# Ring loads issued by ScalarE, two staging places for split chunks, six chunks normalised in the setup

### What does this kernel compute?

```python
def reference(x, WQ, WK, WV, w_int8, weight_scale, bias):   # x: 16 x 2048 x 1024 f32
    h = layernorm(x)                                        # over the last axis
    q = einsum('bse,ke->bsk', h, WQ)
    k = einsum('bse,ke->bsk', h, WK)
    v = einsum('bse,ve->bsv', h, WV)
    scores = einsum('bsk,btk->bst', q, k) * 1024 ** -0.5
    attn = softmax(where(tril(scores) == 0, -inf, scores))
    x = x + layernorm(einsum('bst,btv->bsv', attn, v))
    y = layernorm(x)
    y = y * rsqrt(mean(y * y) + 1e-6)
    scale = 127 / clip(max(abs(y)), 1e-5)                   # per row
    y_q = clip(round(y * scale), -128, 127) / scale
    return x + layernorm(einsum('bsd,od->bso', y_q, w_int8 * weight_scale) + bias)
```

### What was edited?

- Ring loads: SyncE issues only the first four of each sequence (for the first sequence in the setup, for the second at the end of attention). Each later one is issued by ScalarE, four items ahead: for a key block right behind the copy of that unit, for value blocks behind the fourth column group of the product.
- Odd chunks below 8 are split into a second place, ln_odd, which is the memory of the two tmp buffers; a chunk's split then waits for the transpose of the chunk before the last one. Chunks from 9 on wait as before.
- Six chunks instead of four are normalised in the setup; chunks 6 and 7 of the first sequence are normalised under key units 1 and 3. Value-weight steps 1, 2, 3 move from key units 1, 4, 7 to 0, 3, 6, and step 0 from setup block 10 to 12.
- The GpSimd sums t1 to t4 rotate through the three tf buffers and no longer begin with a wait for the copy of the first home; their high parts are taken from key unit 8 on, three sums earlier than before. The wait for the sums in front of the first value product moves from ScalarE to the transposes of chunks 8 and up.

```diff
@@ -89,7 +89,7 @@
             return k1.enter_context(nc.sbuf_tensor(nm, shp, dt)).ap()
         xin = [a1(f"xin{i}", [128, E], F32) for i in range(2)]
         ln = a1("ln", [128, 2 * E])
-        tmp = [a1(f"tmp{i}", [128, 512], F32) for i in range(2)]
+        tmps = a1("tmp", [128, 2, 512], F32)
         ring = [a1(f"ring{i}", [128, 2 * E]) for i in range(4)]
         tf = a1("tf", [128, 3, 512], F32)
...
@@ -105,6 +105,8 @@
         dd = a2("dd", [128, E], F32)
         yy = a2("yy", [128, E], F32)
     ident_f = tf[:, 0, 0:128]
+    tmp = [tmps[:, 0], tmps[:, 1]]
+    ln_odd = tmps.rearrange("p a c -> p (a c)").bitcast(BF16)
...
@@ -126,7 +128,7 @@
         return flat(v[:, 12 + m % 2]).bitcast(F32) if up(s, m) else xin[m % 2]
     def ln_buf(s, m):
-        t = flat(v[:, 14 + m % 2]) if up(s, m) else ln
+        t = flat(v[:, 14 + m % 2]) if up(s, m) else ln_odd if m < 8 and m % 2 else ln
         return t.rearrange("p (h a c) -> p h a c", h=2, a=2)
...
@@ -264,22 +266,22 @@
         return len(pieces(i)) if i < NCH else 0
-    NORM_AT = {7: 0, 9: 1, 11: 2, 13: 3}
-    WV_AT, WV_KG = {10: 0}, {1: 1, 4: 2, 7: 3}
-    STAT_AT = {0: 5, 2: 6, 3: 7, 8: 8, 12: 9}
-    HIGH_AT = {0: 4, 1: 5, 3: 6, 4: 7, 9: 8, 13: 9}
+    NORM_AT = {7: 0, 8: 1, 10: 2, 11: 3, 13: 4, 14: 5}
+    WV_AT, WV_KG = {12: 0}, {0: 1, 3: 2, 6: 3}
+    STAT_AT = [{0: 6, 2: 7, 8: 8, 12: 9}, {0: 5, 2: 6, 3: 7, 8: 8, 12: 9}]
+    HIGH_AT = [{1: 6, 3: 7, 9: 8, 13: 9}, {0: 4, 1: 5, 3: 6, 4: 7, 9: 8, 13: 9}]
     CHUNK_UNDER = {k: 10 + k for k in range(6)}
-    SUMS_AT = {9: [0], 10: [1, 2], 11: [3], 12: [4, 5], 13: [6], 14: [7], 15: [8]}
-    SUMS_UNDER = {0: [9], 1: [10], 2: [11], 3: [12, 13, 14, 15]}
+    SUMS_AT = {8: [0, 1, 2], 9: [3], 10: [4], 11: [5, 6], 12: [7], 13: [8, 9], 14: [10], 15: [11]}
+    SUMS_UNDER = {(0, 0): 12, (0, 1): 13, (0, 3): 14, (1, 0): 15}
     def sums_at(G, w):
...
@@ -381,6 +383,15 @@
         else:
             wait_full(eng, "KG", s, G, 1 if G else a, b)
+    def load_item(eng, n):
+        if items[n][0] == "KG":
+            out, src = ring[n % 4], h_d[items[n][4]]
+        else:
+            _, _, _, k, r = items[n]
+            out = ring[n % 4].rearrange("p (j c) -> p j c", j=2)
+            src = wvs_d[W_OPS.index(PROD[k][0]), 2 * r:2 * r + 2].rearrange("j p c -> p j c")
+        eng.dma_start(out=out, in_=src).then_inc(ring_in[n % 4], 16)
     def wait_lo(eng, s, m):
...
     def wait_ln_read(eng, s, m):
-        if up(s, m):
-            if m >= 2:
-                wait_lt(eng, s, m - 2)
-        elif m > (4 if s else 0):
+        if m > 8:
             wait_lt(eng, s, m - 1)
+        elif m >= 2 and not (s and m in (4, 5)):
+            wait_lt(eng, s, m - 2)
     def wait_pt(eng, u):
...
@@ -441,28 +451,13 @@
             c = ORD[m]
             ld(x_buf(s, m), x_d[s, c * 128:(c + 1) * 128, :], x_in[n % 2])
-        fed = [0]
-        def feed(kind, s, G, a, b):
-            while fed[0] <= item[kind, s, G, a, b]:
-                n = fed[0]
-                if s and items[n][1] == s and n - item["KG", s, 0, 0, H_UP] < 4:
-                    wait_full(SY, "AV", s - 1, NCH - 1, 1)
-                elif n >= 4:
-                    wait_used(SY, n - 4)
-                if items[n][0] == "KG":
-                    if n < EC:
-                        SY.wait_ge(hs_out[items[n][4] // 4], 16)
-                    ld(ring[n % 4], h_d[items[n][4]], ring_in[n % 4])
-                else:
-                    _, _, _, k, r = items[n]
-                    if n == item["V", 0, 0, 0, 0]:
-                        SY.wait_ge(vs_out, 16 * 4)
-                    o = W_OPS.index(PROD[k][0])
-                    ld(ring[n % 4].rearrange("p (j c) -> p j c", j=2),
-                       wvs_d[o, 2 * r:2 * r + 2].rearrange("j p c -> p j c"), ring_in[n % 4])
-                fed[0] += 1
+        def load_ring(n):
+            s = items[n][1]
+            if s:
+                wait_full(SY, "AV", s - 1, NCH - 1, 1)
+            else:
+                SY.wait_ge(hs_out[items[n][4] // 4], 16)
+            load_item(SY, n)
         def load_h_up(e, s):
...
@@ -478,6 +473,9 @@
             wait_lo(SY, s, m)
             if m == 4 and s == 0:
                 wait_full(SY, "H", 15)
+            if m >= 8 and (h == 0 if s else m in (9, 11)):
+                x = c if s else m - 9
+                SY.wait_ge(g_t, sums_before(s, 0) + 4 * x + 4)
             if m == 8:
                 SY.wait_ge(v_cp, s + 1)
...
@@ -560,17 +558,24 @@
         load_x(0, 2)
         transpose(0, 1)
         load_x(0, 3)
+        transpose(0, 2)
+        load_x(0, 4)
+        transpose(0, 3)
+        load_x(0, 5)
+        spill_wv(0)
+        stage_wv(1)
         spill_h(0)
         spill(0, 0)
-        spill_wv(0)
-        stage_wv(1)
-        transpose(0, 2)
-        load_x(0, 4)
         spill(0, 1)
-        transpose(0, 3)
-        load_x(0, 5)
+        transpose(0, 4)
+        load_x(0, 6)
         spill(0, 2)
         spill(0, 3)
+        transpose(0, 5)
+        load_x(0, 7)
+        spill(0, 4)
+        for n in range(4):
+            load_ring(n)
         spill_h(1)
         def prepare(s, m):
...
@@ -583,39 +588,19 @@
         for s in range(NSEQ):
-            for w, (h, e) in enumerate(kg_units(0)):
-                if w < N_TAIL and s:
-                    continue
-                if w + 3 < 2 * EC:
-                    if ("KG", s, 0, *kg_units(0)[w + 3]) in item:
-                        feed("KG", s, 0, *kg_units(0)[w + 3])
-                else:
-                    feed("V", s, 0, 0, min(1, w + 3 - 2 * EC))
+            for w in range(N_TAIL if s else 0, 2 * EC):
                 if s and w == N_TAIL:
                     prepare(s, 4)
                     prepare(s, 5)
-                if w in HIGH_AT:
-                    prepare(s, HIGH_AT[w])
+                if w in HIGH_AT[min(s, 1)]:
+                    prepare(s, HIGH_AT[min(s, 1)][w])
                 if s == 0 and w in WV_KG:
                     spill_wv(WV_KG[w])
                     if WV_KG[w] < 3:
                         stage_wv(WV_KG[w] + 1)
-            for k in range(7):
-                if k < 6:
-                    feed("V", s, 0, k + 1, 1)
-                else:
-                    feed("KG", s, 1, 0, 1)
-                if k in CHUNK_UNDER:
-                    prepare(s, CHUNK_UNDER[k])
-                else:
-                    spill(s, NCH - 1)
-            for e in range(EC):
-                if e + 2 < EC:
-                    feed("KG", s, 1, 0, e + 2)
-                else:
-                    feed("V", s, 1, 0, e + 2 - EC)
-            for k in range(6):
-                feed("V", s, 1, k + 1, 1)
+            for k in CHUNK_UNDER:
+                prepare(s, CHUNK_UNDER[k])
+            spill(s, NCH - 1)
             load_q(s, 0)
             load_q(s, 1)
...
@@ -645,7 +630,8 @@
                     transpose(s + 1, 3)
                     spill(s + 1, 2)
                 if nxt and i == NCH:
-                    feed("KG", s + 1, 0, 0, 6)
+                    for e in range(H_UP, EC):
+                        load_ring(item["KG", s + 1, 0, 0, e])
                 if n_pieces(i + 1) > 1:
                     if i:
...
@@ -706,22 +692,25 @@
             m = 8 + 2 * c if g else c
             wait_lt(GP, s, m)
             wait_lt(GP, s, m + 1 if g else 4 + c)
-            if g == 0:
-                GP.wait_ge(v_cp, s + 1)
+            b12, b22 = b_op(g, "B12", c), b_op(g, "B22", c)
+            b11, b21 = [xt(s, m)[:, i] for i in range(2)]
+            t1, t2, t3, t4 = [tf[:, (n + q) % 3] for q in range(4)]
+            if n:
+                GP.wait_ge(v_tl, n - 1)
+            GP.tensor_tensor(t1, b12[:, 0], b11[:, 0], ALU.subtract)
+            then(GP.tensor_tensor(t2, b12[:, 1], b11[:, 1], ALU.subtract))
+            GP.tensor_tensor(t1, t1, t2, ALU.add).then_inc(g_t, 1)
+            GP.wait_ge(g_t, n + 1)
+            then(GP.tensor_tensor(t2, b22[:, 0], t1, ALU.subtract))
+            GP.tensor_tensor(t2, t2, b22[:, 1], ALU.add).then_inc(g_t, 1)
+            GP.wait_ge(g_t, n + 2)
             if n:
                 GP.wait_ge(v_tl, n)
-            b11, b21, b12, b22 = [b_op(g, x, c) for x in ("B11", "B21", "B12", "B22")]
-            then(GP.tensor_tensor(tf[:, 0:2], b12, b11, ALU.subtract))
-            GP.tensor_tensor(tf[:, 0], tf[:, 0], tf[:, 1], ALU.add).then_inc(g_t, 1)
-            GP.wait_ge(g_t, n + 1)
-            then(GP.tensor_tensor(tf[:, 1], b22[:, 0], tf[:, 0], ALU.subtract))
-            GP.tensor_tensor(tf[:, 1], tf[:, 1], b22[:, 1], ALU.add).then_inc(g_t, 1)
-            GP.wait_ge(g_t, n + 2)
-            then(GP.tensor_tensor(tf[:, 2], tf[:, 1], b11[:, 0], ALU.subtract))
-            GP.tensor_tensor(tf[:, 2], tf[:, 2], b11[:, 1], ALU.subtract).then_inc(g_t, 1)
+            then(GP.tensor_tensor(t3, t2, b11[:, 0], ALU.subtract))
+            GP.tensor_tensor(t3, t3, b11[:, 1], ALU.subtract).then_inc(g_t, 1)
```

(62 more changed lines are left out.)

### What did one profiled run look like?

How to read it: one execution, slowest core, us unless ns; L and a number is a source line. 1 busy time by engine, 2 the same in 40 slices (tenths; PEclk the granted TensorE clock), 3 DMA queues, 4 the chain that set the end, 5 groups by cost and what they waited for, 6 DMA issues and landing times.

```text
span 1708.8 us, 21770 instructions; the slowest of 8 cores (1697.9 to 1708.8 us)
## 1 busy us (share of the span) xinstructions
PE 1556.4 (91%) x7360; PEld 716.1 (42%) x7360; DVE 817.3 (48%) x1604; ACT 439.1 (26%) x814; POOL 338.4 (20%) x267
## 2 busy tenths in 40 slices
PE   7966586999999999999998787999999999999993
PEld 3422232444444444444433332444444444444441
DVE  4434334422233656665685444422133556656565
ACT  4433234322211212122232333422221111212111
POOL 0111453042010111101121254034010011111011
PEclk9988798999999999999999898999999999999996
DMA  7597846611343332434485656711235233444332
GB/s 213 139 232 205 205 134 177 185 51 60 111 139 96 73 99 85 112 82 116 131 194 162 196 160 142 212 66 50 99 124 124 69 88 99 95 110 91 81 85 62
DMA packets 226556, 211.65 MB, mean 124 GB/s; under 512 B 176528, under 2 KB 176528, under 8 KB 226448
## 3 DMA queue, kind: packets, MB, share of 16 engines
q1 hardware_dynamic: 217376, 177.24, 39.7%
q0 software_dynamic: 9072, 33.03, 6.2%
HBM read 122.16 MB, written 45.09 MB: 98 GB/s over the span
## 4 chain that ended last, share of the span: by engine, by line
PE 68%; DMA 8%; DVE 8%; issue 5%; ACT 5%; POOL 3%; SPq 2%; DVEq 0%; ACTq 0%; POOLq 0%
PE ps L845 7%; PE ps L847 7%; PE ps L846 7%; PE ps L868 6%; PE ps L867 6%; PE ps L866 6%; PE ps L880 5%; PE ps L804 4%; PE ps L805 4%; PE ps L806 4%; PE ps L826 4%; PE ps L828 4%; PE ps L830 4%; DMA ring<-h_s 2%; DMA vst<-wv 2%
## 5 line engine op out<-in xcount | busy, mean ns | idle before, releaser
L846 PE MATMUL ps<-kg,qb 128*128 128x512 bf16 (+3 forms) x640 | 219.2, 347 | 0.0
L845 PE MATMUL ps<-kg,qb 128*128 128x512 bf16 (+3 forms) x640 | 219.2, 347 | 0.0
L847 PE MATMUL ps<-kg,qb 128*128 128x512 bf16 (+3 forms) x640 | 218.9, 347 | 0.0
L749 POOL TENSOR_TENSOR yy<-xc,yy 128x1024 f32<-128x1024 f32 x31 | 72.7, 2345 | 676.6 <-ACT yy L1030 676.6
L866 PE MATMUL ps<-v,pt 128*128 128x512 bf16 x544 | 206.2, 379 | 0.1
L867 PE MATMUL ps<-v,pt 128*128 128x512 bf16 x544 | 206.2, 379 | 0.0
L868 PE MATMUL ps<-v,pt 128*128 128x512 bf16 x544 | 206.2, 379 | 0.0
L880 PE MATMUL ps<-wfb,qt 128*128 128x512 bf16 x512 | 124.5, 400 | 31.7 <-DMA qt<-qn 31.5
L826 PE MATMUL ps<-ring,v 128*128 128x512 bf16 x256 | 100.9, 394 | 35.7 <-DMA ring<-wv_s 35.7
L1158 DVE TENSOR_TENSOR kg<-ps,kg 128x512 bf16<-128x512 f32 x64 | 43.9, 690 | 176.0 <-ACT kg L970 175.9
L936 ACT ACTIVATE stc<-stc,c 128x1 f32<-128x1 f32 x96 | 28.2, 294 | 386.7 <-DVE stc L1244 208.7
(11 more groups left out here) (162 smaller groups left out, 2738.2 us busy)
## 6 DMA issues: line engine op xcount, KB each, us to landing
ring<-wv_s SPq DMA_DIRECT2D x56, 512.0 KB, 4.7
ring<-h_s SPq DMA_DIRECT2D x36, 512.0 KB, 5.8
qb<-q_s SPq DMA_DIRECT2D x32, 512.0 KB, 4.4
xc<-x POOLq DMA_DIRECT2D x32, 512.0 KB, 4.6
out<-yy POOLq DMA_DIRECT2D x31, 512.0 KB, 5.2
xin<-x SPq DMA_DIRECT2D x28, 512.0 KB, 5.1
wv_s<-vso SPq DMA_DIRECT2D x4, 1792.0 KB, 12.5
q_s<-ko SPq DMA_DIRECT2D x12, 512.0 KB, 6.7
```

The costliest lines, as they stand in the source:

```text
L749: GP.tensor_tensor(yy, xc[i % 2], yy, ALU.add).then_inc(g_o, 1)
L845: T.matmul(ps[:, 0:w], qh, kh, start=(j == 0), stop=False)
L846: T.matmul(ps[:, 0:w], qh, kl, start=False, stop=False)
L847: t = T.matmul(ps[:, 0:w], ql, kh, start=False, stop=(j == EC - 1 and k + 1 < len(ws)))
```

### How fast was the old version?

| what | us |
|---|---|
| median of 3 runs | 1710.49 |
| the profiled execution's own time | 1710.05 |
| span of its slowest core | 1708.8 |
| TensorE matmuls busy | 1556.4 (91%) |
| VectorE, ScalarE, GpSimd busy | 817.3, 439.1, 338.4 |
| TensorE busy in 80 to 120, 120 to 160, 160 to 200 us | 26.80, 34.33, 15.76 |
| TensorE busy in 200 to 240, 240 to 280, 280 to 320 us | 31.30, 32.41, 33.04 |
| TensorE busy in 880 to 920, 920 to 960, 960 to 1000 us | 34.86, 26.30, 38.57 |
| TensorE busy in 1000 to 1040, 1040 to 1080 us | 32.96, 30.02 |

### What happened to the run time?

Change in run time: -1.2%.

| | median, us | ratio to before, 95% interval |
|---|---|---|
| before | 1736.23 of four runs (1710.49 of the first three) | |
| after | 1689.47 | 0.9876 [0.9834, 0.9918] |

The fastest of the four runs was 1706.74 us before and 1687.70 us after; the ratio leaves disturbed runs out (in one run of the changed kernel, 1937.13 us, the granted clock of one die was 0.80 to 0.81) and is the figure to use: 1.2% faster, some 21 us. I had forecast 1660 us, 50 us faster, with a range of 1635 to 1690 us. The span of the profiled execution fell from 1708.8 to 1686.7 us.

A forecast was written before the change was run, and what follows sets the result against it. TensorE was taken as starved by DMA issue order, not bandwidth or evictions. First sequence 20 + 5.6 + 7 + 12 = 45 us, second 20, so 65 off 1710; less 15 held back, 50 gained: 1660 us, range 1635 to 1690.

The forecast's parts named there:

- The first key unit: First sequence's first unit, 13.2 us wait for a 14.25 us transpose to leave ln: second place removes it, 7 us gained.
- The wait of 29.9 us at key unit 8: First sequence: ring load behind SyncE's order; preloading four blocks leaves only chunk 7's transpose, 20 of 29.9 us gained.
- The value blocks, 12 of 18.7 us: First sequence's ring waits for value blocks: 12 of 18.7 us go, as ScalarE's stream has no transposes to wait behind.
- that reserve: Whole kernel: 15 us held back for new waits, of ScalarE on GpSimd's earlier sums and of transfers pulled closer together.
- The second sequence, 20 of 30.7 us: Second sequence's ring-load waits, 17.0 + 13.7 us: 20 of 30.7 us gained, since only late value blocks can still stall.
- The other side: Rival: same bytes packed shorter keep transposes slow, TensorE waits for chunks 4 to 7; 1685 us; within 2%, chance 0.28.

### Why was the prediction right in direction and wrong in size?

**The main cause of the measured outcome.** The change gains 21 us (ratio 0.9876), and it keeps all of that without the new way of issuing the ring loads: with SyncE issuing them again and all else kept, the kernel took 1686.79 us (0.9871). The second staging place is not needed either (1681.96 us without it, 0.9844). What is left, the new order of the setup, of the value-weight steps and of the sums, gives the gain. The transposes of chunks 0 to 3 now go out ahead of the spills of H and of the value weights, so TensorE starts its first key unit 13.9 us earlier; when the first sequence's scores begin it is 13.3 us ahead. That these are the same microseconds is not shown, since the lead is gone in between, at the first value product. The rest, about 10 us, comes in the second sequence, whose value products for G = 0 take 81.3 us in place of 98.3 us. What caps the gain is the chain of the value-weight steps in the first sequence: step 2 (which holds chunk 7), step 3, the copies and the sums. With the work of steps 1 to 3 left out the kernel took 1641.13 us, 44 to 48 us less than the changed kernel.

The ring part is not worthless: put alone into the kernel before, it gave 1695.75 us (0.9950). It gives nothing on top of the rest; as the traces have it, that is because both end at the same gate, the first value product, and the rest of the change holds that gate. How, stands below under the value blocks.

**The first key unit.** Of the 13.2 us that TensorE waited in front of the first key unit I had put 7 down as gained, by the second staging place. The size was too small, 13.9 us came off, and the reason was wrong: with one staging place the first unit starts within 0.3 us of the same time. The 14.25 us for the transpose of chunk 2 were time behind some 6 MB issued in the 12 us ahead of it in SyncE's queue. That transpose also goes out 8 us earlier now, since chunk 2 is normalised earlier in the setup; how much of the 13.9 us each gave was not measured.

**The wait of 29.9 us at key unit 8: the step that failed.** I had the ring load out of the way, chunk 7's transpose landing near 170 or, with value-weight step 2 moved one unit earlier, near 160 us, and counted 20 us. Three things were wrong. First, step 2 did not come earlier: its load now goes out behind four preloaded ring blocks and half of H, 4 MB, and chunk 7's transpose was issued at 166.62 us as against 162.82 us before. With those 4 MB put behind the load, the loaded weights were there 13.5 us earlier on the same core; with chunk 7 put ahead of step 2, unit 8 came 12.9 us closer to unit 0. Secondly, I added this gain to that of the first unit. The wait ended some 13 us earlier than before, at about 171 us in place of 184 us; it also began some 9 us earlier, because of the first unit, and stayed 25.9 us long. Thirdly, the next gate stood still. The first value product starts 223.3 us after the first matmul before and 223.7 us after, so that even what came off here was lost again.

**The value blocks, 12 of 18.7 us.** The waits for them fell to 4.3 us, more than I took. But TensorE now waits 21.1 us for accumulators, because ScalarE and VectorE empty them in the same streams in which they wait for the value-weight steps and the sums. With the ring loads on ScalarE alone, in the kernel before, the first value product starts at 211.0 us, so the ring part does win 12.3 us there. In the changed kernel it starts at 223.7 us, and at 222.7 us with the ring loads on SyncE. What holds it in both shows in the streams. With step 3 moved from key unit 7 to 6, VectorE's copy of the first home (the first group of transposed chunks, copied into v) stands behind step 3 and starts at 198.37 us in place of 164.45 us; ScalarE, which takes the sums earlier, waits 10.6 us for that copy and 13.4 us for GpSimd's sums before it empties the accumulators. No run put the copy or the sums back alone, so their shares are not shown. I had kept 15 us back for such new waits, of ScalarE on the earlier sums among them; the kind was right, but the late copy and the later step 2 were not in it. In all 13.3 us came off the first sequence, where I had 45 us before that reserve.

**The second sequence, 20 of 30.7 us.** About 10 us were gained there in all, and its first key stage is slower: from key unit 4 to key unit 8 it takes 39.3 us, 34.9 us before. The 12.0 us ring wait became a wait of 18.2 us for chunk 7, because the transpose of chunk 6, issued at 940.08 us, took 13.91 us to land (9.9 to 16.7 us over the eight cores). With the ring loads on SyncE's queue, behind the transposes, it took 4.3 us. In the changed kernel ScalarE's ring loads (q10) share the DMA engines with it (940 to 954 us):

```profile
q10 hardware_dynamic: 442, 1.59, 54.7%
q1 hardware_dynamic: 2147, 0.80, 49.4%
```

The Trainium skill, page "DMA: Bandwidth & Descriptors", section "Issuing engines are not separate DMA queues", says that transfers started by ScalarE, SyncE or GpSimd end up on the same 16 DMA engines and interleave, so that a second issuing engine saves issue time only. The two shares above agree: both queues moved data in the same 14 us, with 104.1% of the 16 engines' time between them. That the crowd made the transpose slow is read from kernels that differ in more than that. It seems to hang on when the loads go out more than on who issues them: with one staging place the ring loads are also on ScalarE, but three of them went out 4.6 us and more after the transpose of chunk 6, at 940.39 us, and it landed in 4.4 us. No run changed the loads' timing alone.

The gain of this sequence lies under its value products for G = 0: 98.3 us before, 81.3 us after, 84.5 us with the ring loads back on SyncE, 90.2 us with the ring part alone. So both parts shorten them. 11.0 of the 17.0 us are less waiting for the ring (17.0 us before, 6.0 us after); the rest goes with TensorE's granted clock, which was 0.79 from 1040 to 1080 us before and 0.96 after; the 10.0 us wait for the ring lies in that stretch before, and no wait of that kind above 3.3 us after.

**The other side** as I saw it, 1685 us because the same bytes in a shorter stretch keep the transposes slow, was near the measured 1689 us. Its mechanism was part of the answer: the crowd was there (the queue 101.0% busy from 125 to 160 us), and with the steps left out 14.2 of the 25.9 us of wait for chunk 7 remain. All of the 21.1 us for accumulators go with the steps, and this side did not have them.

**Left open.** Which part of the new order (the earlier sums, their three rotating buffers, the moved wait) speeds the second sequence's value products was not run by itself. That the order gives the gain is shown by elimination: the ring part and the second place were each taken out, never both, and the order of the setup was not run alone. Step 3 back at key unit 7, so that the copy of the first home goes ahead of it again, is the run that I would do next.

### What carries over to other kernels?

When a late load ends a wait, look for what else is due at the same point and when it would come with that load gone. Here the transpose of chunk 7 would end the same wait only 13 us sooner than the ring load did, and no more than that could be won. Add gains along a chain by the absolute time of the next gate, not by the length of each wait. And before moving megabytes forward into a queue, look for the small transfer behind them on which the next stage hangs: with 4 MB put behind the 1 MB load of step 2 the first value product came 8.3 us earlier on the same core (ratio 0.9827 [0.9777, 0.9876] as against 0.9876 [0.9834, 0.9918]; the intervals overlap). Likewise, when a step moves one place forward in an engine's stream, look at what it overtakes: step 3 overtook a 2.5 us copy, and that copy came 34 us later.

### What did the runs show of the hardware that I had not expected?

Issuing a transfer is not always cheap. A transpose often took 1.7 to 2.0 us to issue, and 12.25, 13.87, 15.10 and 16.71 us behind some 6 to 8 MB of transfers issued in the 20 us before; all that time SyncE issued nothing else.

Loads on a second hardware queue took their share beside an urgent transpose: the transpose of chunk 6 in the second sequence landed after 4.3 us with the ring loads behind it in its own queue, after 13.9 us with three of them issued on ScalarE's queue within 2 us of it, and after 4.4 us with three on ScalarE's queue 4.6 us and more behind it. By the Trainium skill, page "DMA: Bandwidth & Descriptors", section "Queues, rings and completion order", each DMA engine goes round the queues that have work, packet by packet. In the 14 us from the issue of the slow transpose, 54.7% of the 16 engines' time went to ScalarE's queue and 49.4% to SyncE's, which is in keeping with it.
